# Order of ScalarE's copies between a recurrence and the attention behind it: K rows, Q rows and spreads ahead of the x rows and the table of exp

**Profiler page.** One profiled execution on the slowest core, in us unless ns is written; L12 is line 12 of the kernel. 1 busy time (PEld: TensorE's weight loads), 2 busy tenths in 40 slices (PEclk: granted clock), 3 DMA queues, 4 the chain that ended last, 5 costly groups with the idle time before them and its releaser, 6 DMA issues.

```text
span 468.5 us, 23985 instructions; the slowest of 8 cores (464.0 to 468.5 us)
## 1 busy us (share of the span) xinstructions
PE 433.5 (93%) x7137; PEld 318.0 (68%) x7137; DVE 419.6 (90%) x2641; ACT 319.7 (68%) x1698; POOL 295.7 (63%) x628
## 2 busy tenths in 40 slices
PE   0499999999999999999999999999999996799995
PEld 0499777666776777676766776676776674477773
DVE  2898799999999999999999999999999976899961
ACT  1457675677878787877777777868785856466641
POOL 2438677357788778867676878687777662033343
PEclk9999999999999999999999999999999999899999
DMA  7980000010002001000200020002000102534541
GB/s 173 323 315 8 2 4 3 4 27 4 3 8 67 4 3 49 27 4 4 70 4 4 3 71 5 4 5 70 4 4 11 63 2 73 176 109 119 139 156 69
DMA packets 10417, 25.70 MB, mean 55 GB/s; under 512 B 1712, under 2 KB 1712, under 8 KB 9904
## 3 DMA queue, kind: packets, MB, share of 16 engines
q1 hardware_dynamic: 9712, 23.60, 16.1%
q10 hardware_dynamic: 576, 0.56, 0.6%
HBM read 15.77 MB, written 8.39 MB: 52 GB/s over the span
## 4 chain that ended last, share of the span: by engine, by line
PE 71%; DVE 8%; issue 6%; DMA 6%; ACT 4%; POOL 3%; SPq 1%; POOLq 1%; DVEq 0%; ACTq 0%
PE psum L563 24%; PE psum L575 15%; PE psum L551 14%; PE psum L683 5%; DMA wemb_f<-w_emb 4%; PE psum L477 3%; PE psum L640 2%; DVE stage_out L1110 2%; PE psum L570 2%; PE psum L660 2%; DVE psum L1129 2%; PE psum L649 1%; DMA v_scratch<-wemb_f 1%; DMA x_all<-v_scratch 1%; DVE tanh_delta L1152 1%
## 5 line engine op out<-in xcount | busy, mean ns | idle before, releaser
L563 PEld LDWEIGHTS psum<-tanh_delta,coup_hi 128*128 128x128 f16 x4096 | 123.1, 97 | 35.4 <-DVE tanh_delta L1152 9.5
L563 PE MATMUL psum<-tanh_delta,coup_hi 128*128 128x16 f16 x4096 | 144.8, 171 | 1.9 <-DVE tanh_delta L1152 1.1
L575 PE MATMUL psum<-coup_hi,ident 128*128 128x256 f16 x641 | 131.0, 275 | 1.8 <-DVE stage_out L1110 1.3
L850 ACT ACTIVATE tanh_f<-stage_out 128x32 f32<-128x32 f32 x384 | 70.4, 225 | 70.6 <-DVE stage_out L1110 68.6
L1402 POOL TENSOR_TENSOR pd_part<-p_part,drive 128x64 f32<-128x64 f32 x192 | 60.3, 328 | 44.4 <-ACT p_part L836 44.2
L1110 DVE TENSOR_TENSOR stage_out<-psum,known 128x32 f32<-128x32 f32 x512 | 80.3, 188 | 8.2 <-PE psum L563 4.9
L1129 DVE SCALAR_TENSOR_TENSOR psum<-stage_out,psum 128x64 f32<-128x64 f32 x320 | 71.3, 223 | 0.8 <-DVE stage_out L1110 0.5
L575 PEld LDWEIGHTS psum<-coup_hi,ident 128*128 128x128 f16 x641 | 45.0, 96 | 36.7 <-issue 35.1
L563 PEld LDWEIGHTS psum<-tanh_moved,coup_lo 128*128 128x128 f16 x1000 | 47.2, 99 | 27.6 <-issue 20.5
L563 PE MATMUL psum<-tanh_moved,coup_lo 128*128 128x16 f16 x1000 | 61.9, 170 | 1.0 <-DVE stage_out L1110 0.9
L1152 DVE TENSOR_TENSOR tanh_delta<-tanh_f,psum 128x32 f16<-128x32 f32 x384 | 60.7, 186 | 1.4 <-ACT tanh_f L850 0.7
(11 more groups left out here) (162 smaller groups left out, 954.5 us busy)
## 6 DMA issues: line engine op xcount, KB each, us to landing
x_all<-v_scratch SPq DMA_DIRECT2D x8, 512.0 KB, 5.1
v_scratch<-v_row SPq DMA_DIRECT2D x14, 256.0 KB
wqkv_f<-w_qkv SPq DMA_DIRECT2D x1, 3072.0 KB, 26.3
x_all<-x_T SPq DMA_DIRECT2D x4, 512.0 KB, 25.6
wemb_f<-w_emb SPq DMA_DIRECT2D x1, 2048.0 KB, 17.1
x_scratch<-x_row SPq DMA_DIRECT2D x8, 256.0 KB
x_in<-x_scratch SPq DMA_DIRECT2D x8, 256.0 KB, 5.4
out<-wemb_f SPq DMA_DIRECT2D x8, 256.0 KB, 5.0
```

The costliest lines, as they stand in the source:

```text
L563: mm = pe.matmul(ps_chunk(chunk), w[:, k, chunk * P:(chunk + 1) * P], x[:, k, :], start=(anew and k == 0 and chunk % 2 == 0), stop=(k == C ...
L575: pe.matmul(ps_fill[:, 0:FILL_PIECE], ident_16[:, :], coup_hi[:, 0, 0:FILL_PIECE], start=False, stop=True, skip_group_check=True)
L850: act.activation(tanh_of(n)[:, half], stage_in(n)[:, half], ACT.Tanh, scale=to_q[s]).then_inc(tanh_f32_ready, 1)
```

**Timings so far.**

| what | value |
|---|---|
| time, median of 3 runs | 471.41 us (469.27 to 471.69) |
| the profiled execution's own time | 470.08 us |
| its span, slowest core (core 2) | 468.5 us |
| spans of the 8 cores | 464.0 to 468.5 us |
| TensorE / VectorE / ScalarE busy | 433.5 / 419.6 / 319.7 us |
| table load of exp on ScalarE (L927), at 392.49 | 1.28 us |
| first scores (L640) start | 397.30 us |
| TensorE idle ahead of `attend(0)` (L660) at 407.39 | 2.50 us, from 404.89 |
| granted clock 402 to 404, and 404 to 460 | 0.78, and 1.00 |

**Computes.**

```python
# x: (128, 64, 512), cond: (128, 512)
def derivative(q, p, drive):
    return (q - q**3 / 3 - p + drive + tanh(q) @ coupling.T + bias,
            EPSILON * (q + ALPHA - BETA * p))
# 64 steps of RK4 (four derivatives each), q and p clipped to +-20, q0 = p0 = cond, drive = x[:, t]
x = x + q_trace
# attention, 16 heads of 32, a sequence of 64 tokens
scale, shift = split(cond @ W_emb + b_emb, 2)
xn = rms_norm(x, g_norm) * (1 + scale) + shift
q, k, v = heads(xn @ W_qkv)
q, k = rms_norm(q, g_q), rms_norm(k, g_k)
o = softmax(q @ k.T * 32**-0.5) @ v
x = x + o + o @ W_out
```

**Modification.** ScalarE's order in the joint was: table of exp, two x rows copies, K copies (last tile), first spread, first half of Q, second spread. It becomes: K copies, first spread, both halves of Q, second spread, two x rows copies, table of exp. The second half of Q's last rows was VectorE's, in two instructions behind its first spread; it is now one of ScalarE's.

```diff
             root(0)
-            act.activation(first_exp[:, :], minus_half[:, :], ACT.Exp)
+            keep_qk(LAST, 1, ps_qkv[1], range(2))
+            spread_KT(0)
+            keep_qk(LAST, 0, ps_qkv[0], [0])
+            keep_qk(LAST, 0, psum[:, 1, :], [1])
+            spread_KT(1)
             for half in range(2):
                 copy_x1_row(LAST, slice(half * PIECE, (half + 1) * PIECE), 1)
-            keep_qk(LAST, 1, ps_qkv[1], range(2))
-            spread_KT(0)
-            keep_qk(LAST, 0, ps_qkv[0], range(1))
+            act.activation(first_exp[:, :], minus_half[:, :], ACT.Exp)
...
-            spread_KT(1)
             exp(0)
             copy_PT(0)
...
                 spread_KT(0)
-                dve.wait_ge(qk_turned, 4 * TILES)
-                dve.wait_ge(gqk_ready, 1)
-                for g in range(G // 2, G):
-                    o = dve.tensor_scalar(QT_parts[1][:, g - G // 2, :, LAST * TT:T],
-                                          psum[:, 1, g * P:(g + 1) * P].rearrange("p (t b) -> p b t", b=B),
-                                          gqk_col[:, 0:1], None, ALU.mult)
-                o.then_inc(QT_ready, 1)
```

**Effect.** Change in run time: +0.91%.

| | before | after |
|---|---|---|
| median | 470.33 us (8 runs) | 474.47 us (8 runs) |
| ratio of the times | | 1.0091, 95% interval 1.0065 to 1.0117 |
| spans of the 8 cores | 464.0 to 468.5 us | 466.8 to 473.8 us |
| profiled execution's own time | 470.08 us | 475.32 us |

The change made the kernel slower by 0.91%, some 4.3 us. One of the 8 runs after, of 483.24 us, had a lower clock on the cores of one die and is not in the ratio.

What follows compares the result with a forecast made beforehand. The prediction took the chain through ScalarE's x rows copies, the V store and the V load as the bound: 471.41 + 3.25 = 474.7 us, with some 2 us for the clock 476.6 us, 8 times in 10 within 473.9 to 478.4.

Steps and rivals of the forecast that it cites:

- the chain runs through the x rows and V, not through the scores: Joint behind the recurrence: x rows copies, x store, V store and V load set attend(0)'s start; scores' 1.2 us gains nothing.
- the x rows start 3.25 us later: ScalarE in the joint: 4.14 us of pieces plus 0.25 us of gaps start x rows at 397.15 instead of 393.89.
- nothing gives the delay back: Behind attend(0): the chain is TensorE's alone for some 45 us, so the full 3.25 us reaches the end, 474.7 us.
- its strongest rival: At attend(0): first softmax, not V's read-back, sets the start; scores' 1.2 us comes through, 470.2 us; no separate chance given.
- the clock falls and costs some 2 us: TensorE idles some 7 us ahead of attend(0); the loop's first pair then runs at half speed, likelier than not.
- the delay of V: SyncE's V store and load behind the late x rows: attend(0) delayed 3.25 us, both DMA legs staying as long.

**Why the prediction was right, and where its sizes were off.**

The main cause: the change puts ScalarE's two copies of x rows 2.88 us later (from 15.55 to 18.43 us behind the recurrence, the same on all 8 cores within 0.1), the V stores stand behind the x store in SyncE's queue (issued at 19.82 us instead of 16.93), and the first attention step waits for V to come back from DRAM. TensorE then idles 5.3 to 7.1 us, its granted clock falls to 0.50, and the first 32 matmuls of the first pair take 1.97 or 1.98 us on all eight cores, against 1.15 on seven before. Moving those two copies alone, with everything else of the kernel before kept, made it take 474.8 us, a ratio of 1.0087 against 1.0091 for the whole change.

**That the chain runs through the x rows and V, not through the scores: right.** The first scores did start 1.33 us earlier, and nothing of it was clear of the noise at the end. With the x rows put back first and the rest of the change kept, the kernel took 469.94 us (0.9991 of before). With V stored and loaded ahead of x and the x rows left late, it took 469.59 us (0.9997). The V stores were issued at 19.8 us when they stood behind the wait for x rows, and at 16.1 us when they stood ahead of it, with the x rows equally late.

**That the x rows start 3.25 us later: right in kind, too large by 0.4 us.** The sum took 4.14 us of pieces and added 0.25 us of gaps. In the trace there are no gaps to add on the whole: from the first K copy to the x rows it was 4.05 us. The second half of Q and the second spread each started 0.11 us before the piece ahead of them had ended, which more than made up for the small gaps elsewhere.

**That nothing gives the delay back: wrong in size.** The prediction carried the whole delay of the x rows to the start of the first attention step. On the slowest core before, which it was worked out from, V did set that start. But four of the eight cores had not waited for V there; by the profile they waited 1.4 us for ScalarE's copy of the probabilities, so what the prediction named as its strongest rival, that the first softmax sets the start, held on those four. On the mean of the cores that step moved from 28.18 to 30.71 us, 2.53 us. And behind it TensorE's chain was not alone on five cores: with the clock at 1.00 they took 62.2 us from that step to the end, against 61.1 us on the slowest core, and TensorE waited 0.5 us for VectorE in the first output projection. On two more the clock fell in or ahead of the first pair, and they took 62.6 and 62.9 us. The mean before was 62.2 us, against 61.2 us where V is late but the wait is filled and the clock holds: with the clock held, about 1.0 us of the late start is given back. What the late V costs with the clock held was measured at a ratio of 1.0037, some 1.7 us, and not 3.25.

**That the clock falls and costs some 2 us: right, and it was more than half of the loss by the means.** On the slowest core the granted clock fell to 0.50 some 2.7 us after TensorE had stopped (402.9 to about 405.6 us) and rose about 6 us after its restart. From the first attention step to the second it took 7.51 us, against 4.64 us (407.39 to 412.03) on the slowest core before. All eight cores restarted slow, where one had before. With 40 matmuls that nothing reads put into the wait the changed kernel took 473.2 us, and its clock held on five cores. With 52 it took 472.12 us, and all eight cores restarted at full clock; it lost 0.37% instead of 0.91%, which puts some 2.5 us on the clock. In the changed kernel the clock fell ahead of the restart on all eight cores, in waits of 5.3 to 7.1 us; with the wait filled but for at most 1.69 us it was 1.00 over the first pair on all eight.

The 2 us in the predicted sum were the author's estimate for a granted clock that falls in the wait: a first pair at half speed for about as long as the low clock had lasted behind the start of the first scores. In the kernel before, on core 2, the clock was 0.51 ahead of 400 us by the earlier trace rows, and low for some 5.6 us behind that start, to about 402.9 us, by the stretches that follow (same columns):

```profile
400.00:402.00 2.00, 1.96 (x12) 0.85 (x10) 1.57 (x4) 0.63 (x1) 0.00 (x0) 0.50 0.23 87
...
402.00:404.00 2.00, 2.00 (x16) 0.96 (x13) 2.00 (x4) 0.63 (x1) 0.00 (x0) 0.78 0.10 14
```

No run shows the 2 us themselves; in their place the runs showed a clock of 0.50 for some 6 us behind the restart on the slowest core, worth some 2.5 us by the ratios.

**The time.** Predicted were 476.6 us on a base of 471.41 us, 5.2 us more. The medians gave 474.47 on 470.33 us, and the ratio 4.3 us; the base, from three runs, was itself 1.1 us above the median of eight. The term that was mis-sized is the delay of V, taken at 3.25 us and worth some 1.7 us at the end; the clock, taken at some 2 us, was worth some 2.5 us. That the clock is a separate term is shown by the runs with filled waits. The split is good to some 1.4 us, since the two ratios are uncertain by some 1.2 and 0.7 us. The traces give much the same: from the first attention step to the end it was 63.4 us on the mean in the changed kernel, and 61.2 us where the clock held, 2.2 us less.

**What to carry to other kernels.**

Before copies are reordered on an engine that is not the bottleneck, ask which of them feeds a store or load whose landing restarts the main engine, and what stands behind that store in its queue: here two copies of 0.66 us together decided 4 us. Where the order must stay, give the long round trip its own place ahead in the queue; V ahead of x undid the whole loss (0.9997 of before). Where the granted clock falls in a longer idle of TensorE, as it did here to 0.50 in idles of 5.3 to 7.1 us, price that idle twice, once as delay and once as slower work behind it (1.97 or 1.98 us for 32 matmuls instead of 1.15). And look at the wait on every core before a delay is carried to the end in full: here four of eight did not wait for the transfer, and five had another engine's work close behind it.

**What the runs showed that was not expected.**

An earlier V did not help. With the x rows first, the first attention step began at 27.05 us, 1.1 us earlier than before, and with V stored first at 26.69 us, 1.5 us earlier; both kernels took the time of before (0.9991 and 0.9997). In the profiles of both, the slowest core had its clock at 0.50 at that step (1.98 us for its 32 matmuls, after 3.3 to 3.6 us of idle), and needed 63.6 to 63.9 us from there to the end instead of 61.2. What an earlier start brings is thus partly lost again to the clock. The clock is not all of it. Three cores of these two profiles held 1.00 and still took 62.0 to 62.5 us from that step to the end, and on them TensorE waited 0.3 to 0.55 us for VectorE in the first output projection, as on five cores before. With V stored first, core 2 took 62.33 us, and by the timeline:

```profile
410.75 1.17 PE L692 MATMUL psum<-wout_hi,xg_lo 128*128 128x512 f32 x4 [0.55 <-DVE xg_lo L1331]
```

How much of the time each of the two takes was not measured apart.

The length of the idle ahead does not settle alone whether the clock falls. In the kernel before, core 2 idled 2.50 us ahead of the step and kept 1.00, and core 6, after 2.96 us, took 1.15 us for the step but had a clock of 0.54 between 408 and 410 us, in the middle of the first pair. With 40 matmuls in the wait, a core that idled 2.13 us lost its clock and one that idled 1.85 us kept it.

The read-back of V, the same bytes each time, had very different legs by core: in the profile after, from its issue to the start of the first attention step it took 3.8 us on core 7 (26.18 to 29.96) and 5.6 us on core 5 (26.20 to 31.77). That spread is as large as the cost of the late V itself, and it has a part in which core is the slowest: core 5 was it (473.8 us), though core 6 had ended the recurrence 0.35 us later (473.1 us).
